# One block of the second expert layer's down product in plain fp32, on 8 Trainium2 cores

**Trace summary.** The page is one execution under the profiler, slowest core; times in us unless marked ns, Lnnn a source line. Parts: engine busy times, 40 slices in busy tenths (PEclk is TensorE's granted clock), DMA queues, the critical chain, the costliest instruction groups (busy, mean ns, idle before and its releaser), DMA issues.

```text
span 461.9 us, 8087 instructions; the slowest of 8 cores (457.8 to 461.9 us)
## 1 busy us (share of the span) xinstructions
PE 408.2 (88%) x2955; PEld 324.8 (70%) x2955; DVE 333.0 (72%) x744; ACT 225.9 (49%) x366; POOL 122.4 (27%) x130
## 2 busy tenths in 40 slices
PE   2878999999999879999898799999878976989985
PEld 2577998898898777687676556565454766878872
DVE  3976756855763848897745476798988773999977
ACT  1724455565563546244221735337475235786840
POOL 0014134325337020000001033242436302363500
PEclk9997999999999999999898899999999998998999
DMA  7975265865765552727504622123730616399432
GB/s 217 336 213 149 87 161 205 253 177 174 253 199 167 203 148 91 245 71 159 114 21 122 175 54 54 43 62 85 248 125 1 236 62 193 124 313 274 169 115 90
DMA packets 23157, 71.45 MB, mean 155 GB/s; under 512 B 4872, under 2 KB 7432, under 8 KB 20546
## 3 DMA queue, kind: packets, MB, share of 16 engines
q1 hardware_dynamic: 18898, 59.11, 43.0%
q0 software_dynamic: 4208, 11.70, 8.4%
HBM read 53.91 MB, written 9.44 MB: 137 GB/s over the span
## 4 chain that ended last, share of the span: by engine, by line
PE 54%; DVE 24%; issue 7%; DMA 5%; ACT 5%; SPq 3%; POOL 1%; DVEq 0%; ACTq 0%; POOLq 0%
PE ps L1837 26%; PE ps L2002 8%; PE ps L2207 4%; DVE gu_lo L1236 4%; PE ps L2179 3%; SPq L589 3%; PE ps L1933 3%; DVE block_max L1686 2%; DMA rows<-h_rows,token_row 2%; ACT gu_hi L925 2%; PE ps L2187 2%; PE ps L2219 2%; DMA pair<-y_rows 1%; PE ps L2284 1%; DVE stats L1262 1%
## 5 line engine op out<-in xcount | busy, mean ns | idle before, releaser
L1236 DVE TENSOR_TENSOR gu_lo<-gu_raw,gu_hi 128x704 fp32r<-128x704 f32 (+1 forms) x63 | 56.4, 920 | 26.2 <-ACT gu_hi L925 21.8
L796 POOL DMA_INDIRECT rows<-h_rows,token_row x31 | 34.5, 1112 | 100.7 <-DVE result_row L1376 92.3
L1686 DVE TENSOR_REDUCE block_max<-ps 128x4 f32<-128x512 f32 x64 | 42.2, 685 | 19.6 <-PE ps L2179 18.8
L925 ACT ACTIVATE gu_hi<-gu_raw 128x704 fp32r<-128x704 f32 (+1 forms) x68 | 49.7, 755 | 11.5 <-PE ps L2284 9.3
L1198 ACT ACTIVATE pair<-ps 128x1024 f32<-128x1024 f32 x32 | 32.6, 1022 | 23.2 <-PE ps L2219 23.2
L906 POOL TENSOR_TENSOR x_sb<-x_sb,block_weight 128x256 f32<-128x256 f32 x27 | 20.2, 750 | 77.1 <-DVE block_weight L1729 76.6
L806 POOL DMA_INDIRECT y_rows<-y_sb,result_row x20 | 22.8, 1142 | 55.4 <-ACT y_sb L1019 46.0
L1837 PE MATMUL ps<-rowsT_hi,gu_hi 128*128 128x288 f32 (+1 forms) x192 | 34.6, 302 | 2.2 <-issue 2.2
L1854 PE MATMUL ps<-const 128*128 128x128 f32 x194 | 28.7, 309 | 8.3 <-DVE counts L1646 8.3
L2002 PE MATMUL ps<-dn_hi,actsT 128*128 128x512 f32 (+3 forms) x102 | 35.8, 408 | 0.0
L1837 PE MATMUL ps<-rowsT_hi,gu_lo 128*128 128x288 f32 (+1 forms) x192 | 33.3, 295 | 0.6 <-issue 0.6
(11 more groups left out here) (210 smaller groups left out, 912.5 us busy)
## 6 DMA issues: line engine op xcount, KB each, us to landing
gu_raw<-w_gu SPq DMA_DIRECT2D x14, 1408.0 KB
dn_raw<-w_dn SPq DMA_DIRECT2D x16, 768.0 KB
pair<-y_rows SPq DMA_DIRECT2D x10, 512.0 KB, 4.7
kst<-kT_hi SPq DMA_DIRECT2D x62, 64.0 KB, 2.0
gu_raw<-w_attn SPq DMA_DIRECT2D x3, 1024.0 KB
x_sb<-w_gu SPq DMA_DIRECT2D x2, 1408.0 KB, 8.0
x_sb<-x SPq DMA_DIRECT2D x4, 512.0 KB, 7.3
kst<-kT_lo SPq DMA_DIRECT2D x31, 64.0 KB, 2.0
```

The source lines that it names most:

```text
L796: nc.gpsimd.indirect_dma_start(out=rows[0:rows_of_block, slot, :], out_offset=None, in_=h_rows, in_offset=bass.IndirectOffsetOnAxis(ap=tok ...
L925: nc.scalar.activation(gu_hi[:, j % 2, cols], gu_raw[place][:, cols], ACT.Copy).then_inc(gu_hi_done, 1)
L1236: v.tensor_tensor(gu_lo[:, j % 2, cols], gu_raw[raw_place(j)[0]][:, cols], gu_hi[:, j % 2, cols].bitcast(F32), ALU.subtract).then_inc(gu_l ...
L1686: v.tensor_reduce(block_max[:, q, half * HALF_BLOCKS:(half + 1) * HALF_BLOCKS, h], bank.rearrange("p (j k) -> p j k", k=P), AX.X, ALU.max) ...
```

**Old kernel.**

- time, median of 3 runs: 466.7 us (464.3 to 468.59)
- span of the profiled execution, slowest core (core 7): 461.9 us
- spans of the 8 cores: 457.8 to 461.9 us
- PE busy: 408.2 us, 88%
- VectorE (DVE) busy: 333.0 us, 72%
- ScalarE (ACT) busy: 225.9 us, 49%
- GpSimd (POOL) busy: 122.4 us, 27%
- second expert layer's loop (from the first gate product to the last down product): about 390 to 452 us of the span

**Task.**

```python
x = x + 0.5 * ffn(layernorm(x), gate_up_proj, down_proj, router_w)     # first expert layer
x = x + attention(layernorm(x), w_qkv, w_out, b_out)
x = x + 0.5 * ffn(layernorm(x), gate_up_proj, down_proj, router_w)     # second expert layer

def ffn(x, gate_up_proj, down_proj, router_w):   # 8 experts, D = 512, H = 352, the best 2 of each token
    h = x.reshape(-1, D)
    probs = softmax(h @ router_w.T)
    vals, idx = top_k(probs, 2)
    combine = zeros(T, E).at[arange(T)[:, None], idx].add(vals / vals.sum(-1, keepdims=True))
    for gup, dp, cw in zip(gate_up_proj, down_proj, combine.T):
        gate, up = split(h @ gup.T, 2, axis=-1)
        acc = acc + cw[:, None] * (silu(gate) * up @ dp.T)
```

**Change tried.** In the second expert layer only, the third block of rows of the down product is one plain fp32 matmul, from the raw weight and a plain fp32 copy of the transposed activations, instead of three fp32r matmuls. ScalarE and VectorE split two blocks of the down weight (two chunks of 512 columns instead of 768), and their high and low parts of the activations shrink from 384 to 256 columns; VectorE has one more copy of 128 columns out of PSUM per expert, ahead of its subtraction. The raw buffer is now read by TensorE until the expert's down product has ended, so the load of the next-but-one down weight also waits for that product; in SyncE's order it now comes behind the load of the gate and up weights of the same iteration instead of ahead of it.

```diff
--- before.py
+++ after.py
@@ -635,6 +635,8 @@
                     sp.wait_ge(dn_lo_done, (j - 1) * DN_CHUNKS)
                     if j - 2 < NE:
                         sp.wait_ge(y_full, blocks.n[0, j - 2, 2])
+                    else:
+                        sp.wait_ge(y_full, blocks.n[1, j - 2 - NE, LAST[1]])
                 sp.dma_start(dn_raw[:, j % 2, :], w_dn[j % NE]).then_inc(dn_in[j % 2], 16)
 
             def load_pairs(m):
@@ -688,10 +690,10 @@
                             load_gu(K_ITEM)
                             load_pairs(0)
                     else:
+                        if i + 4 < NE:
+                            load_gu(GU_BASE[1] + i + 4)
                         if i and i + 1 < NE:
                             load_dn(DN_BASE[1] + i + 1)
-                        if i + 4 < NE:
-                            load_gu(GU_BASE[1] + i + 4)
                 return run
 
             def sweep(m):
@@ -928,7 +930,7 @@
                 if chunks.start == 0:
                     dn_buffer_free(act, j)
                     act.wait_ge(dn_in[j % 2], 16 * (j // 2 + 1))
-                size = DN_COLS // DN_CHUNKS
+                size = D if j >= DN_BASE[1] else DN_COLS // DN_CHUNKS
                 for c in chunks:
                     cols = slice(c * size, (c + 1) * size)
                     nc.scalar.activation(dn_hi[:, j % 2, cols], dn_raw[:, j % 2, cols], ACT.Copy).then_inc(dn_hi_done, 1)
@@ -1005,7 +1007,7 @@
             def back_acts(b):
                 act.wait_ge(acts_full, blocks.n[b] - blocks.firsts)
                 act.wait_ge(y_full, blocks.n[b] - 1)
-                nc.scalar.activation(actsT_hi[:, 0:HT * P], ps[:, ACTS_BANK, 0:HT * P], ACT.Copy).then_inc(acts_hi, 1)
+                nc.scalar.activation(actsT_hi[:, 0:(HT - 1) * P], ps[:, ACTS_BANK, 0:(HT - 1) * P], ACT.Copy).then_inc(acts_hi, 1)
 
             def back_y(b):
                 slot, before = blocks.slot[b], blocks.slot_free[b]
@@ -1464,8 +1466,9 @@
 
             def back_acts(b):
                 dve.wait_ge(acts_hi, blocks.n[b])
-                v.tensor_tensor(actsT_lo[:, 0:HT * P], ps[:, ACTS_BANK, 0:HT * P], actsT_hi[:, 0:HT * P].bitcast(F32),
-                                ALU.subtract).then_inc(acts_lo, 1)
+                v.tensor_copy(acts[:, 2, 0:P], ps[:, ACTS_BANK, (HT - 1) * P:HT * P])
+                v.tensor_tensor(actsT_lo[:, 0:(HT - 1) * P], ps[:, ACTS_BANK, 0:(HT - 1) * P],
+                                actsT_hi[:, 0:(HT - 1) * P].bitcast(F32), ALU.subtract).then_inc(acts_lo, 1)
 
             def sweep(m):
                 lane = sweeps[m]
@@ -2049,7 +2052,12 @@
                 pe.wait_ge(y_copied, blocks.n[b] - 1)
                 item = dn_item(b)
                 pe.wait_ge(dn_lo_done, (item + 1) * DN_CHUNKS)
-                results(item % 2).then_inc(y_full, 1)
+                for n, (c, a, w) in enumerate(p for p in PARTS if p[0] < HT - 1):
+                    pe.matmul(ps[:, Y_BANK, :], (actsT_lo if a else actsT_hi)[:, c * P:(c + 1) * P],
+                              (dn_lo if w else dn_hi)[:, item % 2, c * D:(c + 1) * D], start=n == 0, stop=False)
+                pe.wait_ge(dn_in[item % 2], 16 * (item // 2 + 1))
+                pe.matmul(ps[:, Y_BANK, :], acts[:, 2, 0:P],
+                          dn_raw[:, item % 2, (HT - 1) * D:HT * D], start=False, stop=True).then_inc(y_full, 1)
 
             def sweep(m):
                 lane = sweeps[m]
```

**After the run.** The edit cost 1.3% of the run time.

The changed kernel takes 472.0 us (median of 4 runs, 471.0 to 474.4) against 466.4 us for the kernel before in the same comparison: a ratio of 1.0131, 95% interval 1.0086 to 1.0176. It is slower by about 6 us, where 464.4 us and a range of 461.0 to 468.0 us were forecast. Runs in which the cores of one die had a lower granted clock are left out of all medians and ratios here. The profiled execution has spans of 462.3 to 470.7 us over the eight cores.

What follows compares the result with a forecast made beforehand. The prediction took most iterations of the last 70 us as VectorE-bound, the rest as TensorE-bound; about 3 us saved less 0.7 us for the later load gave about 2.3 us off 466.7 us: 464.4 us, range 461.0 to 468.0 us.

Steps and rivals of the forecast that it cites:

- most of this is absorbed; I charge 0.7 us: Second expert layer, later down-weight loads: ScalarE's lead over VectorE hides most of the lateness, leaving a loss of 0.7 us.
- The landing was set near 408 us: Expert 2's down weight, behind 1,408 KB of gate and up weights, lands near 408 us; ScalarE wanted it at 405.99 us.
- The slack by which ScalarE runs ahead: In the last 70 us ScalarE runs ahead of VectorE by 2 to 4 us, absorbing most of the late load.
- The part on the later experts: From expert 5 on no gate and up load stands ahead, so the down-weight loads arrive in time.
- three matmuls for one of twice the length: TensorE's down product: the exchange saves some 0.25 us for each block, which pays in TensorE-bound iterations.
- five or six bound by VectorE: Of eight experts in the last 70 us, five or six are VectorE-bound, the rest TensorE-bound; about 3 us less in all.
- VectorE's saving: Per expert 0.45 us less: smaller chunks save 0.55, the subtraction loses about 0.13, the new copy adds about 0.2 us.
- strongest way to the other side: ScalarE's down-weight wait delays copies and splits 2 us in three iterations: loses 5, gains 3, about 469 us; over 1% slower 0.09.

**Why the prediction was wrong.**

**The main cause is the late load of the down weights.** The change lets a raw down weight be overwritten only once the product two experts back has ended, and issues its load behind 1,408 KB of gate and up weights. With that load order and wait put alone into the old kernel, no arithmetic changed, it took 474.6 us against 465.6 us, ratio 1.0191 (1.0128 to 1.0255). With the arithmetic of the change kept and the load early again, it took 467.7 us, ratio 1.0044 (1.0014 to 1.0075), against 1.0131 (1.0086 to 1.0176) for the change. By the difference of the ratios, 0.87% or about 4 us of the change's 6 us are the load. The two parts, 1.91% and 0.44%, add up to more than the whole, 1.31%; why was not tested.

**The step that failed: "most of this is absorbed; I charge 0.7 us".** The prediction saw that the load of expert 2's down weight would come behind the gate and up load, and that ScalarE wanted it at 405.99 us. It sized the lateness too low in three places.
- The landing was set near 408 us, some 6.5 us after the first down product's end. The first such load took 11.1 us on core 0, and ScalarE alone sat idle for 6.62 us. In the old kernel the load left 10.2 us ahead of its use; now it left 4.5 us ahead of the moment when ScalarE was ready for it.
- The slack by which ScalarE runs ahead was taken as 2 to 4 us, and it absorbed 3.1 us of the first wait. The rest reached VectorE (3.51 us) and TensorE (3.82 us) in that one iteration. ScalarE's waits for down weights add up to 12.4 to 16.7 us over the cores, against 0 to 3.6 us before. Behind ScalarE's split in its order stand the copies that VectorE needs next, so the later waits told on VectorE as well, even where it had its down weight in time: over the stretch it waited for ScalarE for 8.7 to 15.5 us, against 3.1 to 3.8 us before.
- The loads of experts 2, 3 and 4, which have a gate and up load ahead, made ScalarE of core 0 wait for 6.62, 2.49 and 2.65 us. The part on the later experts nearly held: from expert 5 on that core waited for 1.66 us in all.

In the old kernel the load of expert 2's down weight ran in a gap: 124 GB/s in the 8.5 us ahead of the first down product's copy, 31 GB/s after the change, both on core 0. In the 12.19 us behind it the changed kernel moves 269 GB/s: the load has company there. The Trainium skill ("DMA: Bandwidth & Descriptors", section "Queues, rings and completion order") says that each DMA engine consumes the descriptors of one queue in ring order. The trace agrees: with only the two loads' order swapped in the old kernel, and no wait added, the load landed 12.6 us after its issue on one core, where one with no other beside it took 4.3 us. That kernel took 473.9 us, and ScalarE's three waits of that core came to 13.4 us. The swap has a second effect, which the prediction did not name: the down weight's load now also stands behind SyncE's wait for the gate and up buffer, and left 0.4 us ahead of the first copy instead of 5.7 us. With the old order but the wait for the product kept, the changed kernel took 470.5 us: its first such load had nothing issued ahead of it in its own iteration and took 7.0 us beside the gate and up load behind it, and the next met the gate and up load of the iteration before and landed after 10.3 us.

**A cost that the prediction left out: TensorE's clock.** Where VectorE let it stand idle for 3.82 us, the matmuls behind ran at the lower of its two levels, 1.2 GHz instead of 2.4: the granted clock from 420.99 to 426.20 us of core 0 is 0.50. Its six fp32r and one plain matmul took 4.64 us there, where an iteration earlier they took 2.52 us: about 2 us in that iteration. This follows from the late load and is not needed for the loss. Cores 3 and 6 had a granted clock of 1.00 over the whole stretch and took 55.7 and 54.4 us for it, against 50.9 and 51.1 us before; the two longest, 59.8 and 60.9 us, had 0.91 and 0.92.

**The second failed step: "three matmuls for one of twice the length".** The prediction names no row for this length. The old kernel has one: its last products are plain fp32 of the same shape, and stand in the trace as eight records in 3.67 us, for four calls. So a plain fp32 matmul is two records, 0.43 us apart in the changed kernel, 0.86 us in all, and nearly four times as long as an fp32r matmul, not twice. Nine fp32r matmuls took 2.37 us before, six and the plain one 2.52 us after, so each block costs TensorE 0.15 us more, where 0.25 us less were forecast. The Trainium skill ("FP8 and Floating Point Precision", section "TensorE Precision Notes") states four passes through the array for true fp32. The trace agrees: two records of 0.43 us, 0.86 us for 512 columns, are close to four times the 0.23 us from one fp32r matmul's start to the next. With the load early and the plain matmul over half its columns, 0.43 us less for each block, the stretch from the first to the last down product fell from 52.7 to 50.4 us (medians of the cores). The time was 465.6 us, ratio 1.0001 (0.9965 to 1.0038), an interval that overlaps the 1.0044 (1.0014 to 1.0075) with the whole matmul.

**The third failed step: "five or six bound by VectorE".** VectorE's saving came nearly as forecast, 0.39 us for each expert instead of 0.45: two chunks of 685 instead of 949 ns save 0.53 us, the smaller activation split 0.14 us (550 to 412 ns), and the new copy costs 0.28 us. It bought nothing. On core 7 of the old kernel VectorE was busy for (nearly) all of only two of the seven iterations, 10.29 of 10.50 us and 8.30 of 8.30 us; the prediction read the second of these and took it for most. In the last three of the seven, in which no gate and up load runs, the time from one down product's copy to the next was 7.9, 6.3 and 4.0 us on all eight cores before, 8.0 to 8.1, 6.5 and 4.1 us with the changed arithmetic and the load early, and 7.6 to 7.7, 6.1 and 3.7 us with the plain matmul halved as well. They go up and down with TensorE's product, not with VectorE's 0.39 us. Over the whole stretch with the load early VectorE was busy for 42.6 to 43.2 us instead of 45.2 to 46.2 us, but waited for ScalarE for 6.7 to 8.4 us instead of 3.1 to 3.8 us, and with the plain matmul halved for 3.9 to 6.1 us: ScalarE copies the product out before it makes what VectorE needs next, so a longer product holds both. Even with the load early and the matmul at its forecast length the kernel only equalled the old one. What the new copy costs on this path stays open, as a kernel without the copy was not tried.

The prediction's own strongest way to the other side, ScalarE's wait holding up what stands behind it, was the mechanism that came; it had about 469 us for it, with 2 us in each of three iterations, which make 6 and not the 5 us that it used, and a gain of 3 us set against them. The three waits came to 11.8 us on core 0, and the gain to none.

**What to carry to other kernels.**

When a tile is read for longer than before, look first at what loads into it: find the issue of the next load in the timeline, move it to the new release, and count all bytes that stand ahead of it in its queue, those of the iteration before included. A load that runs in a gap of a busy queue is best left there. Swapping two loads in one engine's program also puts the second behind whatever the first waits for. Before an engine is called the limit of a loop, look at every iteration, and at whether it is busy for all of it. Before a duration is taken from a row, compare its count with the number of calls in the program.

**What the runs showed that was not expected.**

- A plain fp32 matmul of 128x512 is two records in the trace, 0.43 us apart at a granted clock of 1.00, 0.86 us in all; an fp32r matmul of the same shape takes 0.23 us.
- A load of 768 KB took 4.3 us with none beside it, 7.0 us when one of 1,408 KB was issued 0.43 us behind it, and 11.1 us when one was issued 1.04 us ahead of it: being first in order did not keep the DMA engines for it.
- The same lateness in the old kernel gave a ratio of 1.0191 (1.0128 to 1.0255), in the changed one 1.0131 (1.0086 to 1.0176). The intervals overlap, so whether it costs less behind smaller splits stays open.
